# A graph network layer on one core: edge counts taken for two tiles in one product, one landing semaphore per group of gathers, and the packed rounds of three engines written out

**Profiler page.** How to read it: one execution, slowest core, us unless ns; L and a number is a source line. 1 busy time by engine, 2 the same in 40 slices (tenths; PEclk the granted TensorE clock), 3 DMA queues, 4 the chain that set the end, 5 groups by cost and what they waited for, 6 DMA issues and landing times.

```text
span 2003.4 us, 33475 instructions
## 1 busy us (share of the span) xinstructions
PE 1496.5 (75%) x7266; PEld 1070.6 (53%) x7267; DVE 1221.3 (61%) x4563; ACT 570.7 (28%) x1575; POOL 1498.0 (75%) x1592
## 2 busy tenths in 40 slices
PE   2766677777777777777777777777777777777776
PEld 1655565555555555555555555555555555555555
DVE  7887475656565656565656565655555555555556
ACT  2324422222222222222222222222222222222222
POOL 7777777777777777777777777777777777777774
PEclk9978887878787878787878787878887878888878
DMA  5222222222222222222222222222222222222221
GB/s 127 59 62 64 57 65 60 64 61 65 62 63 60 64 62 63 62 63 62 63 62 63 62 63 62 63 62 63 62 63 62 63 62 63 62 63 62 63 62 46
DMA packets 96888, 127.01 MB, mean 63 GB/s; under 512 B 31248, under 2 KB 71119, under 8 KB 96862
## 3 DMA queue, kind: packets, MB, share of 16 engines
q0 software_dynamic: 50560, 103.65, 19.9%
q1 hardware_dynamic: 46104, 23.06, 4.1%
q10 hardware_dynamic: 198, 0.00, 0.0%
HBM read 120.15 MB, written 6.40 MB: 63 GB/s over the span
## 4 chain that ended last, share of the span: by engine, by line
POOL 27%; PE 23%; issue 22%; DMA 12%; DVE 8%; ACT 7%; ACTq 1%; POOLq 0%; DVEq 0%; SPq 0%
POOL rows L621 27%; PE msg L1602 17%; DMA rows<-in_x_dram,idx 12%; PE agg L1577 3%; ACT sums_room L687 2%; ACT agg L687 1%; PE msg L1604 1%; ACT counts L687 1%; DVE work L1256 1%; ACT idx L687 1%; DVE codes L1253 1%; DVE onehot L1093 1%; DMA work<-in_src_dram 0%; POOLq L659 0%; DVE root_a L1163 0%
## 5 line engine op out<-in xcount | busy, mean ns | idle before, releaser
L621 POOL DMA_INDIRECT rows<-in_x_dram,idx x1392 | 1316.0, 945 | 427.6 <-issue 372.1
L1577 PE MATMUL agg<-onehot,rows 128*128 128x128 f32 x3090 | 649.8, 334 | 400.4 <-DMA rows<-in_x_dram,idx 385.7
L1577 PEld LDWEIGHTS agg<-onehot,rows 128*128 128x128 f32 x3090 | 485.3, 219 | 537.7 <-issue 535.0
L1602 PE MATMUL msg<-sums_room,w_type 128*128 128x320 f32 (+1 forms) x1552 | 431.4, 432 | 20.8 <-issue 16.9
L1138 DVE SCALAR_TENSOR_TENSOR sums_room<-turn,x_turned 128x128 f32<-128x128 f32 x696 | 145.8, 283 | 404.1 <-PE turn L1621 404.1
L1602 PEld LDWEIGHTS msg<-sums_room,w_type 128*128 128x128 f32 x1552 | 291.3, 195 | 124.1 <-issue 23.4
L1093 DVE TENSOR_TENSOR onehot<-code_T,codes 128x640 f32<-128x640 f32 (+1 forms) x294 | 245.2, 863 | 15.4 <-PE agg L1577 15.4
L687 ACT ACTIVATE idx<-src_T 128x5 int32 (+3 forms) x261 | 52.6, 201 | 596.1 <-PE agg L1577 596.1
L621 POOL DMA_INDIRECT rows<-in_x_dram,src_T x153 | 146.3, 956 | 46.6 <-issue 46.3
L687 ACT ACTIVATE sums_room<-agg 128x512 f32<-128x512 f32 x293 | 172.1, 587 | 27.1 <-PE agg L1577 26.9
L687 ACT ACTIVATE agg<-zeros_f 128x512 f32<-128x512 f32 x294 | 176.6, 601 | 9.4
(11 more groups left out here) (215 smaller groups left out, 1224.3 us busy)
## 6 DMA issues: line engine op xcount, KB each, us to landing
rows<-in_x_dram,idx POOLq DMA_INDIRECT x1392, 2.5
x_next<-in_x_dram SPq DMA_DIRECT2D x97, 64.0 KB
out_dram<-out_tile SPq DMA_DIRECT2D x97, 64.0 KB
x_tile<-in_x_dram SPq DMA_DIRECT2D x96, 64.0 KB
rows<-in_x_dram,src_T POOLq DMA_INDIRECT x153, 2.6
work<-in_dst_dram SPq DMA_DIRECT2D x1, 609.4 KB
work<-in_src_dram SPq DMA_DIRECT2D x1, 609.4 KB
work<-in_edge_type_dram SPq DMA_DIRECT2D x1, 609.4 KB
```

The lines of the kernel that those rows point to most:

```text
L621: nc.gpsimd.indirect_dma_start(out=to, out_offset=None, in_=x[:, :], in_offset=bass.IndirectOffsetOnAxis(ap=index, axis=0),).then_inc(done ...
L1577: last = nc.tensor.matmul(agg[c][:, ds(offs[c][k] * TYPES, CODES)], place[:, start + k, :], onehot[c][:, k, :], start=False, stop=True, sk ...
L1602: nc.tensor.matmul(msg[:, 0:cols], w_type[:, t, :], sums[:, t, 0:cols], start=t == 0, stop=False, skip_group_check=True)
```

**Starting point.**

| what | value |
|---|---|
| time, median of 3 runs | 2008.97 us (2008.47 to 2010.38) |
| the profiled execution: its own time, its span | 2005.14 us, 2003.4 us |
| TensorE matmuls busy (7,266) | 1496.5 us, 75% |
| VectorE busy | 1221.3 us, 61% |
| ScalarE busy | 570.7 us, 28% |
| GpSimd busy (1,592 instructions, 1,580 of them gathers) | 1498.0 us, 75% |
| the chain that ended last, by engine | POOL 27%, PE 23%, issue 22%, DMA 12%, DVE 8%, ACT 7% |
| a gather: median from issue to landing | 2.5 us |
| mean granted TensorE clock | 0.83 of full speed |

**Computes.**

```python
def reference(x, src, dst, edge_type, W, b, w_ih, w_hh, b_ih, b_hh):      # x (12500, 128)
    all_msgs = jnp.einsum('nh,thd->ntd', x, W) + b                        # W (8, 128, 128), b (8, 128)
    msg = all_msgs[src, edge_type]                                        # one row per edge
    messages = jax.ops.segment_sum(msg, dst, num_segments=12500)
    i_r, i_z, i_n = jnp.split(messages @ w_ih.T + b_ih, 3, axis=-1)
    h_r, h_z, h_n = jnp.split(x @ w_hh.T + b_hh, 3, axis=-1)
    r, z = jax.nn.sigmoid(i_r + h_r), jax.nn.sigmoid(i_z + h_z)
    n = jnp.tanh(i_n + r * h_n)
    return _layernorm(x + (1.0 - z) * n + z * x)
```

**Modification.** Three things, and what follows from them.

- Counts: the type mask of a tile is 64 columns wide and no longer 128, and in the packed rounds the masks of two tiles lie side by side, so that one product of 128 mask columns with 128 node columns serves two tiles (the two diagonal quarters of its result are the counts). ScalarE copies the two halves out on different partitions, with the loop row of the lower half into a tile of its own (three copies where there was one), and VectorE adds the two loop rows before it adds them to the windows. The biases stand in four places of `b_type`, by two more small DMAs.
- Landing: in all rounds but the last a group of gathers has one semaphore. TensorE waits once for the whole group and then runs its products, where it waited tile by tile.
- The packed rounds of GpSimd, TensorE and SyncE are written out and no longer loops; those of ScalarE and VectorE stay loops. GpSimd now takes its indices straight from `src_T`, waits for `tiles_done` itself, and waits before the first packed round for the first three copies of fields (the indices); the copies into `idx` on ScalarE are gone. Some waits of TensorE that others imply are gone too.

```diff
@@ -194,10 +195,12 @@
         rows_third = messages_T[:, THIRD:ACC_ROWS].rearrange("p (k d) -> p k d", d=HID)
         b_wide = rows_second[:, 0:TYPES, :].rearrange("p t d -> p (t d)")
         node_mask = [sb(f"node_mask{c}", [P, n, WINDOW], BF16) for c, n in enumerate(EARLY_GROUPS)]
-        type_mask = [sb(f"type_mask{c}", [P, n, P], BF16) for c, n in enumerate(EARLY_GROUPS)]
+        type_mask = [sb(f"type_mask{c}", [P, n, HALF], BF16) for c, n in enumerate(EARLY_GROUPS)]
         onehot = [sb(f"onehot{c}", [P, n, CODES]) for c, n in enumerate(EARLY_GROUPS)]
         counts = sb("counts", [P, 3, WINDOW])
         loops = sb("loops", [1, P], BF16)
+        loop_row = sb("loop_row", [1, 3, WINDOW])
+        loop_counts = sb("loop_counts", [1, 3, WINDOW])
 
         END_COLS = WINDOW + HID
         last_sums = messages_T[:, 0:TYPES * END_COLS].rearrange("p (t n) -> p t n", t=TYPES)
...
@@ -260,6 +263,7 @@
         gates = pb("gates")
         turn = pb("turn")
         xt = cnt[:, 3 * P:4 * P]
+        pairs = cnt[:, 0:3 * P].rearrange("p (c a n) -> p c a n", c=3, a=2)
 
 
         filled = sem("filled")
...
@@ -309,9 +313,9 @@
         offset_spread = sem("offset_spread")
         offset_added = sem("offset_added")
 
-        gathered = [sem(f"gathered{k}") for k in range(EARLY_ROUND)]
-        gathered_second = [sem(f"gathered_second{k}") for k in range(EARLY_ROUND)]
-        idx_ready = [sem(f"idx_ready{c}") for c in range(3)]
+        gathered = [sem(f"gathered{c}") for c in range(3)]
+        gathered_ahead = [sem(f"gathered_ahead{c}") for c in range(3)]
+        gathered_last = [sem(f"gathered_last{k}") for k in range(ROUND + 1)]
         masks_ready = [sem(f"masks_ready{c}") for c in range(3)]
         onehot_ready = [sem(f"onehot_ready{c}") for c in range(3)]
         tiles_done = [sem(f"tiles_done{c}") for c in range(3)]
...
@@ -507,8 +512,8 @@
             sp.dma_start(w_ih_rows[:, :, :], w_ih.rearrange("(a p) h -> p a h", p=P)).then_inc(weights_in, 16)
             sp.dma_start(w_hh_rows[:, :, :], w_hh.rearrange("(a p) h -> p a h", p=P)).then_inc(weights_in, 16)
             sp.dma_start(w_type[:, :, :], w_msg.rearrange("t h d -> h t d")).then_inc(weights_in, 16)
-            sp.dma_start(b_type[TYPE_ROW:TYPE_ROW + TYPES, :], b_msg).then_inc(weights_in, 16)
-            sp.dma_start(b_type[TYPE_ROW + TYPES:TYPE_ROW + 2 * TYPES, :], b_msg).then_inc(weights_in, 16)
+            for row in (TYPE_ROW, TYPE_ROW + TYPES, HALF + TYPE_ROW, HALF + TYPE_ROW + TYPES):
+                sp.dma_start(b_type[row:row + TYPES, :], b_msg).then_inc(weights_in, 16)
             sp.dma_start(bi_row[0:1, :], b_ih.rearrange("(o n) -> o n", o=1)).then_inc(weights_in, 16)
             sp.dma_start(bh_row[0:1, :], b_hh.rearrange("(o n) -> o n", o=1)).then_inc(weights_in, 16)
 
...
@@ -557,7 +562,7 @@
                              zeros_f[0:ACC_ROWS // 2 // WINDOW, 0:WINDOW]).then_inc(loops_zero, 16)
                 for r in range(EARLY - 1, EARLY + 1):
                     round_(r)
-                with sp.Fori(EARLY + 1, LAST) as r:
+                for r in range(EARLY + 1, LAST):
                     round_(r)
                 load_x(last, NODE_LAST)
                 store_out(last - LAG - 1)
...
@@ -627,19 +632,19 @@
 
                 if r >= 3:
                     pool.wait_ge(tiles_done[c], 1 if r == 3 else r)
+                if r == 2:
+                    pool.wait_ge(gathered_ahead[c], n * 16)
                 for k in range(start, start + n):
                     column = r * EARLY_ROUND + k
-                    if r == 2:
-                        pool.wait_ge(gathered_second[k], 16)
                     gather((rows, rows_second, rows_third)[r if r < 3 else 0][:, k, :], src_T[:, column:column + 1],
-                           (gathered_second if r in (1, 2) else gathered)[k])
-
-            def gather_packed(due):
-                for c, n, start in zip(range(3), GROUPS, START):
-                    pool.wait_ge(fits_ready, 1)
-                    pool.wait_ge(idx_ready[c], due)
+                           (gathered_ahead if r in (1, 2) else gathered)[c])
+
+            def gather_packed(r):
+                for c, n, start in groups(r):
+                    pool.wait_ge(tiles_done[c], r)
                     for k in range(start, start + n):
-                        gather(rows[:, k, :], idx[:, k:k + 1], gathered[k])
+                        a = column(r, k)
+                        gather(rows[:, k, :], src_T[:, a:a + 1], gathered_last[k] if r == LAST else gathered[c])
 
             pool.wait_ge(first_index_in, 16)
             gather(rows[:, 0, :], first_index[:, 0:1], gathered[0])
@@ -655,12 +660,11 @@
                 for r in range(2, EARLY):
                     for c, n, start in groups(r):
                         gather_early(r, c, n, start)
-                gather_packed(1)
-                with pool.Fori(2, ROUNDS - EARLY + 1) as due:
-                    gather_packed(due)
-                pool.wait_ge(fields_copied, FIELDS * CHUNKS)
+                pool.wait_ge(fields_copied, CHUNKS)
+                for r in range(EARLY, ROUNDS):
+                    gather_packed(r)
                 pool.wait_ge(tiles_done[2], EARLY)
-                gather(rows[:, SPARE_SLOT, :], src_T[:, SPARE_COL:SPARE_COL + 1], gathered[SPARE_SLOT])
+                gather(rows[:, SPARE_SLOT, :], src_T[:, SPARE_COL:SPARE_COL + 1], gathered_last[SPARE_SLOT])
             with pool.Else():
                 pool.wait_ge(messages_zero, N_MESSAGES_ZERO)
                 nc.gpsimd.dma_start(acc.rearrange("(p r) d -> p (r d)", p=P), messages_T[:, :]).then_inc(g_added, 16)
...
@@ -730,9 +734,6 @@
             def zero_counts():
                 return copy(cnt[:, 0:3 * WINDOW], zeros_f[:, 0:3 * WINDOW])
 
-            def next_indices(r, c, n, start):
-                copy(idx[:, start:start + n], src_T[:, ds(column(r, start), n)]).then_inc(idx_ready[c], 1)
-
             def copy_sums(r, c):
                 act.wait_ge(tiles_done[c], r + 1)
                 wait_used(act, applied, r)
@@ -753,11 +754,12 @@
                     act.wait_ge(loops_added, r - (EARLY - 1))
                 if since(r, EARLY):
                     copy_turned(r - 1)
-                read = copy(counts[:, :, :], cnt[:, 0:3 * WINDOW].rearrange("p (c n) -> p c n", c=3))
                 if since(r, EARLY):
-                    read.then_inc(counts_copied, 1)
+                    copy(counts[0:HALF, :, :], pairs[0:HALF, :, 0, :])
+                    copy(counts[HALF:P, :, :], pairs[HALF:P, :, 1, :])
+                    copy(loop_row[:, :, :], pairs[HALF:HALF + 1, :, 1, :]).then_inc(counts_copied, 1)
                 else:
-                    read.then_inc(counts_read, 1)
+                    copy(counts[:, :, :], cnt[:, 0:3 * WINDOW].rearrange("p (c n) -> p c n", c=3)).then_inc(counts_read, 1)
                     if since(r, 1):
                         copy_turned(r - 1)
                     act.wait_ge(counts_read, r + 1)
@@ -833,8 +835,6 @@
                     fields_as_floats(r)
                 for c, _, _ in groups(r):
                     copy_sums(r, c)
-                    if since(r, EARLY - 1):
-                        next_indices(r + 1, c, GROUPS[c], START[c])
                     for n in FIELD_STEPS.get((r, c), ()) if isinstance(r, int) else ():
                         copy_field(n)
                     if c == 0 and since(r, EARLY):
@@ -1116,9 +1115,13 @@
             def add_loops(r, nodes=None):
                 nodes = nodes or first_nodes(r)
                 dve.wait_ge(counts_copied, r + 1)
+                if since(r, EARLY):
+                    nc.vector.tensor_tensor(loop_counts[:, :, :], counts[0:1, :, :], loop_row[:, :, :],
+                                            ALU.add).then_inc(loops_summed, 1)
+                    dve.wait_ge(loops_summed, r - (EARLY - 1))
                 for c, node in enumerate(nodes):
                     ins = nc.vector.tensor_tensor(loops_T[:, ds(node, WINDOW)], loops_T[:, ds(node, WINDOW)],
-                                                  counts[0:1, c, :], ALU.add)
...
@@ -1541,45 +1544,52 @@
                 return offs
 
             def count_tiles(r, offs):
-                if isinstance(r, int) and r == 0:
+                if r == 0:
                     pe.wait_ge(banks_zero, 1)
-                else:
-                    pe.wait_ge(counts_copied, r)
                 for c, n, start in groups(r):
                     pe.wait_ge(masks_ready[c], r + 1)
-                    for k in range(n):
-                        if early(r):
-                            last = nc.tensor.matmul(cnt[:, ds(offs[c][k] + c * WINDOW, SPAN)], type_mask[c][:, k, :],
+                    if early(r):
+                        for k in range(n):
+                            last = nc.tensor.matmul(cnt[0:HALF, ds(offs[c][k] + c * WINDOW, SPAN)], type_mask[c][:, k, :],
```

(65 more changed lines are left out.)

**After the run.** The edit hardly moved the run time (+0.20%).

The changed kernel takes 2011.75 us (median of 32 runs, 2007.52 to 2014.67), against 2008.03 us for the kernel before (33 runs, 2004.16 to 2011.22) on the same chips. The ratio is 1.0020 with a 95% interval of 1.0014 to 1.0025: slower by 3.7 us or 0.2%, where 2008.0 us was predicted. The profiled executions took 2005.14 us before and 2008.38 us after, with spans of 2003.4 and 2006.7 us.

A forecast was written before the change was run, and what follows sets the result against it. The prediction took GpSimd's issue of the gathers to bound the kernel. It summed 2009.0 - 1.8 (stall at the packed rounds' start) + 1.3 (later drain, extra loop sum) to 2008.0 us, between 2004.0 and 2012.0 us.

The forecast's parts named there:

- The gathers' issue on GpSimd: Whole kernel: 1,580 gathers at about 1.25 us were said to make 1,973 us of the 2,003 us span.
- the absent index copies: Packed rounds: indices are copied 10 us before they are needed, so removing the copy was said only to widen slack.
- The wait by group: TensorE, groups of 5 or 6 tiles: said to end some 2 us later, eating a fifth of the slack.
- TensorE's round fits: Packed rounds: TensorE's 15 us of work in a 20 us round were said still to fit between the landings.
- 10 us of slack: Group 3 in the kernel before: indices copied by 1026.19 us, said to be needed at 1036.2 us.
- what the change adds on VectorE and ScalarE: Additions on engines 61% and 28% busy, which the prediction called small.
- the new sum of the two loop rows: End of the kernel: the extra loop sum was said to add 0.3 to 0.5 us.
- a row that the prediction itself quotes: Start of the packed rounds: GpSimd stands for 3.69 us and the gather starts at 243.05 us.
- the last group wait: Round before the last: waiting by group was said to move the last weights and the drain back 1 to 2 us.
- 1.8 us of the stall: Start of the packed rounds: waiting for the sums directly was said to give back about 1.8 us of 3.69 us.
- 2009.0 - 1.8 + 1.3: Whole kernel: the forecast's sum, with 1.8 us given back at the packed rounds' start and 1.3 us added at the end.

**Why the prediction was wrong.**

**What held.** The gathers' issue on GpSimd bounds the kernel: a step of 0.94 + 0.30 us in a loop or written out, with indices from the small tile or the large one. Written-out code, 133 us less work of TensorE and the absent index copies gave nothing in the packed rounds: the idle time between the gathers there is 409.6 us before and after. The wait by group does end a group's sums later (by 1.7 us for a third group) and does not hold GpSimd: it still finds 9.8 us of slack, and TensorE's round fits. The prediction had read 10 us of slack in the kernel before. It took the last gather but one of the group for the last, which begins 1.25 us later; with that gather the slack before was 11.3 us. Nothing hangs on the difference.

**The step that failed.** The prediction forecast 2008.0 us, 1 us faster than its starting point, and the changed kernel is slower than the kernel before, by 3.7 us. The prediction took what the change adds on VectorE and ScalarE for harmless, since those engines were 61% and 28% busy and off the critical path, and charged the new sum of the two loop rows only 0.3 to 0.5 us, once, in the drain; for the packed rounds it stood at zero. It never asked what the sum reads. Both of its inputs lie in SBUF, and a gather of GpSimd that starts under such a sum waits for it. This is the main cause of the measured slowdown, 2011.75 us for 2008.03. The sum is 1x192 and takes 0.35 us, once in each of 87 rounds; every one of the 28 gathers that began 0.05 to 0.19 us after its start took 0.98 to 1.12 us in place of 0.94. The packed rounds from the 236th gather to the last took 2.6 us more than before in one profile and 4.6 us in another. With a PSUM column as the second input, all else the same (the loop counts of the odd tiles are then left out), 35 gathers began in that same place and took 0.94 or 0.95 us, and the packed rounds took 1678.1 us, 1.0 us less than in the kernel before; the whole kernel took 1.0008 (0.9998 to 1.0017) of the kernel before. Three such sums of 1x512 put into each looped packed round of the kernel before made it 33 us slower; the same three with one input in PSUM made it 1.2 us slower, which isn't clear of the noise (0.9995 to 1.0013).

How much a gather loses depends on where it starts. The one 0.21 us after the start of the sum lost 0.02 us, those at 0.10 us lost 0.13 us and those at 0.05 us 0.18 us: what is left of the sum, less 0.12 us. Those that started up to 0.04 us after it lost nothing (0.94 us), and there the sum was the longer one, 0.39 to 0.43 us for 0.35. So it is a short piece at the start of the gather that meets the sum, and not the 0.94 us as a whole. A round of 20 us and a gather of 1.25 us are nearly in step (16 to one), and the sum met a gather's start in 28 and in 39 of the 87 rounds in two executions.

The kernel before showed the same thing, in a row that the prediction itself quotes: where the packed rounds begin, a gather takes 1.62 us. The prediction read the wait ahead of it and not its length. It starts under a run of six VectorE instructions with both inputs in SBUF that has 0.79 us to go, and it is 0.67 us too long. The next gather takes 1.35 us, under a 1x435 sum of the same kind. All eight profiles have both. The long gather (1.62 to 2.82 us) is too long by the rest of the run less 0.12 us each time.

The Trainium skill, "SBUF — State Buffer", section "SBUF: two separate sides", says that VectorE and GpSimd share a pair of SBUF ports as an exclusive lock, and that a VectorE operation with two SBUF inputs takes part in it against a GpSimd operation that reads SBUF. The traces here agree: a gather reads its indices from SBUF, and it waits (1.12 us for 0.94) with two SBUF inputs and not (0.94) with one. The same page of the Trainium skill, section "Who interferes with whom", adds that a `tensor_tensor` was not seen to stall a DMA issued by GpSimd, and infers that writing descriptors needs only the write side. For these indexed gathers the measurement differs, with 29.65 us in the three-sum run, and it decides.

**The drain.** The prediction charged 1 to 2 us for the last group wait and 0.3 to 0.5 us for the extra sum. The sums of the last round but one did end 1.7 us later against the last gather (16.1 for 17.8 us before its start), and the drain of the profiled execution was 1.7 us longer. The delay reaches the 16 weight products of the last round. In three executions with the wait by group they start 1.0 to 1.4 us after the start of the last gather; with tile waits put back in the last round but one they start 0.1 and 0.2 us before it, and in the kernel before 0.2 us before it. What this is worth in the time stays open in part: with those tile waits alone the kernel measured 1.0017 (1.0008 to 1.0026) of the kernel before, not told apart from the changed kernel's 1.0020. Together with the sum moved to PSUM it measured 0.9990 (0.9981 to 0.9999), and the sum moved alone 1.0008 (0.9998 to 1.0017). The middle values give 0.6 us for that wait in the first comparison and 3.6 us in the second, with intervals that overlap. The drain itself swings by as much with TensorE's granted clock: those 16 weight products took 3.69 us in the profiles of the kernel before and of the changed kernel, and 5.38 us in those of the five edited kernels, and from their start to the end it took 20.4 to 20.7 us in the first and 22.1 to 22.4 us in the others.

**The start of the packed rounds.** The prediction gave back 1.8 us of the stall there, by waiting for the sums directly; the term was mis-sized. The stall shrank by 0.88 us in the first profile (2.81 for 3.69 us), and the stretch around it by 0.8 us. From ScalarE's first copy of these sums to the gather it takes 0.73 us for 2.12, which is 1.4 us less, but that copy came 0.5 us later against the gathers than before. What was gained then ran into the run of VectorE instructions: the gather under it ended at 244.85 us, for 244.67 before, with one more gather issued ahead of it. In a second execution of the changed kernel the stall was only 0.83 us, and the gather under the run took 2.65 us. It isn't a stable gain: the 65 gathers there took 84.9 us and 85.9 us in two executions of the changed kernel, 85.7 us in the kernel before, and 84.9 to 88.8 us in the experiments, with 88.3 us in the kernel before with the three harmless sums.

**The sum as it should have been.** The prediction's own terms were added up too low: 2009.0 - 1.8 + 1.3 is 2008.5 and not 2008, and 1 to 2 us for the wait with 0.3 to 0.5 us for the sum make 1.3 to 2.5 us, of which it took the lowest. With the middle they come to 2009.1, no gain at all. Measured, the terms are -0.8 at the start, +1.7 in the drain, and +2.6 to +4.6 in the packed rounds, which had stood at zero: 3.5 to 5.5 us, against 3.7 us measured over all runs, 4.3 us on the last chip, and 5.0 us taken off there by undoing the two causes.

**What to carry to other kernels.**

When GpSimd's gathers set the pace, the cost of a VectorE instruction isn't its busy time but what it reads: look at every new one for two inputs in SBUF, even on one partition and 0.35 us long, and put one of them in PSUM. A kernel that keeps its constants in a PSUM bank, as this one does with `codes`, may have this reason. And before you call an addition harmless because its engine is off the critical path, look at the lengths of the bounding engine's own instructions one by one. Here one gather of 1.62 us in the kernel before gave the effect away, and after the change a mean of 948 for 946.5 ns hid 28 gathers that were 3.7 us too long together.

**What the runs showed of the hardware.**

- A VectorE `tensor_tensor` on a single partition, with both inputs in SBUF, holds back the start of an indirect gather by up to 0.18 us at 1x192 (0.35 us long) and up to 0.5 us at 1x512 (0.67 us long). The loss is what is left of the sum at the gather's start, less 0.12 us. With one input in PSUM it holds back nothing, at either size.
- Six `scalar_tensor_tensor` back to back (128x256 float32, both inputs in SBUF, 1.95 us) hold a gather to the end of the last one: 2.82 us for 0.94 at the most, in the eight profiles. Of three 1x512 sums back to back a gather waits only for the one that it starts under (at most 0.51 us). Why the two differ isn't known.
- It isn't every VectorE instruction with two SBUF inputs: of 78 gathers that began under a 128x1 `scalar_tensor_tensor` (`root_a`) with 0.15 us or more of it to go, none took over 0.95 us.
- The write of `out_tile` (`tensor_scalar`, 128x128 float32 from SBUF to SBUF, 0.35 us) costs a gather that starts under it up to 0.07 us; so did some of the 1x64 sums of the loop windows (up to 0.05 us).
- Two executions of one kernel differ by more than the effect of this change (2004.2 to 2011.2 us for the kernel before). Profiles show two places for such differences: the stall where the packed rounds begin and TensorE's clock in the drain. In the packed rounds from the 236th gather on, the four profiles without a large SBUF sum lie between 1678.1 and 1679.1 us, which is why the cause is read there.
